# An attention block with split fp32 operands: the value product in two passes, and the softmax denominators from GpSimd

## Chip, core and metric

One NeuronCore of a Trainium2 chip runs the whole program; the other cores are idle. The metric is the device time of one execution in microseconds (us), the median of the runs shown. The engines are TensorE (PE, with its weight loads as PEld), VectorE (DVE), ScalarE (ACT), GpSimd (POOL) and the queue of SyncE (SP), which issues all DMAs of this kernel.

## What is computed

Sixteen images of 512 channels and 1024 pixels (tokens) pass through a multi-head attention with a residual, and then through a channel gate. Cut to what matters:

```
qkv  = xt @ W_qkv + b_qkv                   # xt: 1024 tokens x 512 channels, 8 heads of 64
attn = softmax(q @ k.T * 64 ** -0.5)        # per head, 1024 x 1024
res  = (attn @ v) @ W_out + b_out + xt
y    = relu6(w_fuse @ relu6(w_guide @ mean(res)) normalised by bn_*)
out  = res + y[:, :, None, None]
```

All of it is float32 and must come out nearly as exact as float32. TensorE multiplies in a rounded format (fp32r), so each operand is split: a rounded high part, and a low part, which is the value minus its high part. A product a*b is then a_hi*b_hi + a_hi*b_lo + a_lo*b_hi, three passes over TensorE.

## The kernel before

The five engine programs are written out by hand, each in its own order, and meet at semaphores; the order of the work is set by small tables of numbers (`QK_AT`, `OUT_AT`, `MAX_FROM`, `POOL_LO`, `DEN_AT`, ...) that `beside(h, u)` and the engines' `attention` loops read. A batch (an image) has 8 heads; a head has 16 units `u`, that is two halves of the queries (512 each) by 8 tiles of 128 keys. One unit is a step `g`. In a step:

- PE writes the scores of one key tile against 512 queries to one of three PSUM banks `ps_s` (`scores`, L902 and L903). It needs the bank to be free, which is when `p_raw` of step g-3 was written.
- ACT reads the bank twice: exp into `p_hi` (L531, rounded) and exp into `p_raw` (L539, full). `p_raw` has three buffers and waits for the `p_lo` of step g-3.
- DVE, in 12 of 16 units, or POOL, in the 4 units of `POOL_LO`, subtracts: `p_lo = p_raw - p_hi` (`p_low`, L707; POOL L451).
- PE accumulates the values of step g-LAG, LAG being 3, in `ps_o` (`values`): v_hi*p_hi (L918), v_lo*p_hi (L919), v_hi*p_lo (L925). `v_hi` carries a column of ones for each head, so a 65th output row of `ps_o` is the sum of p, the softmax denominator.

Beside the steps, for the head that follows: the q and k projections in two blocks of 12 matmuls (`qk`, at u = 0 and 3), whose high parts ACT takes from `ps_p` (L490, L492) and whose low parts DVE takes (L649, L653); and the row maxima, 16 matmuls of 512 columns (`row_max`, L875) into two banks `ps_m`, each reduced by DVE (L668), with a small second reduction (L674). The negated maxima become a row of the scores' second operand through a transpose (L881) and SP's DMAs. For the heads done: ACT copies the denominator row (L515), SP spreads it over partitions by DMA, DVE takes the reciprocal (L694), SP brings it back through DRAM as a broadcast, and DVE multiplies (`normalise`, L698) from `ps_o` into `res`, which also frees `ps_o`. Every two heads `res` is split (ACT L521, POOL L439), and the output projection adds to `acc` (PE L842, DVE L687). Between two batches lies the seam: q and k of head 0 and all of v for the next batch (96 matmuls), together with the last steps of the old one. The image of the next batch is loaded and split in heads 6 and 7 (ACT L483, POOL L434). Heads 0 and 1 also carry the last output projection, the gate and the store of the batch before (L771).

Each engine works through its own list strictly in order. VectorE's list in one unit is: the subtraction of the step before, then the maximum, the output addition, the reciprocal and the normalisation, whichever fall on that unit; at u = 1 and 4 the low parts of q and k come too.

Of the kernel before, what the change touches and what calls it, by code (L numbers as in the profile page):

```python
# [91 lines left out]
def lo_done(g):  # L92

    pool = g % UNITS in POOL_LO
    return pool, sum((i % UNITS in POOL_LO) == pool for i in range(g + 1))


LO_POOL = HEADS * len(POOL_LO)
LO_DVE = STEPS - LO_POOL
# [955 lines left out]
```

## Time and profile before

| what | value |
|---|---|
| device time, three runs | 4617.95, 4623.86, 4632.59 us; median 4623.86 |
| span of the profiled execution, first to last instruction | 4597.6 us |
| its own device time | not listed apart; the lowest run is 20.4 us above the span, the median 26.3 us |
| batches | 16, nearly alike; the stretch from one to the next in the middle of the run is 286.0 us |
| matmul instructions | 18984 |
| PSUM | 8 banks of 512 float32 columns: 3 scores, 2 values, 2 maxima, 1 shared |

A busy share in the page is the union of the instructions' times on an engine. Matmuls overlap one another in the pipeline, so their pace is read from their starts, not from their lengths; instructions of VectorE and ScalarE overlap a little as well, so there too the step from start to start tells what one costs in a row of them.

### The profile page before, as it was taken

How to read it: one execution, taken by the hardware profiler on the slowest of the kernel's cores; microseconds unless marked ns; L12 is line 12 of the kernel's file. 1: busy time of each engine (PE TensorE's matmuls, PEld its weight loads, DVE VectorE, ACT ScalarE, POOL GpSimd, SP SyncE). 2: the span in 40 equal slices, each digit the busy share in tenths (PEclk: the TensorE clock that was granted, in tenths of full speed). 3: DMA queues.
4: the chain of work that ended last, by engine and by line, in shares of the span. 5: the costliest groups of instructions: out<-in, count | busy, mean ns of one | idle time of the engine just before them, and what ended most of it. 6: DMA issues, size and time to landing. Idle time of an engine off the chain costs nothing.

```text
span 4597.6 us, 72732 instructions
## 1 busy us (share of the span) xinstructions
PE 4454.5 (97%) x18984; PEld 3495.5 (76%) x18984; DVE 3466.6 (75%) x5841; ACT 2945.0 (64%) x5513; POOL 1138.6 (25%) x777
## 2 busy tenths in 40 slices
PE   7999999999999999999999999999999999999998
PEld 6777777777777777777777777777777777777776
DVE  5877877678677776877878777777777777777786
ACT  5766756667566675766757567566675666657565
POOL 2222312223122231222312223122231222312222
PEclk9999999999999999999999999999999999999998
DMA  2112111121111211112111121111212112111121
GB/s 75 44 40 62 39 46 41 40 60 40 53 34 40 59 44 56 28 40 60 42 59 27 39 63 41 59 28 38 62 43 59 29 36 62 41 58 35 32 62 38
DMA packets 179955, 213.09 MB, mean 46 GB/s; under 512 B 95408, under 2 KB 96944, under 8 KB 179504
## 3 DMA queue, kind: packets, MB, share of 16 engines
q1 hardware_dynamic: 179504, 207.74, 17.2%
q8 instruction: 202, 3.31, 0.3%
q14 instruction: 249, 2.04, 0.2%
HBM read 105.40 MB, written 34.08 MB: 30 GB/s over the span
## 4 chain that ended last, share of the span: by engine, by line
PE 80%; DVE 6%; issue 6%; DMA 5%; ACT 1%; POOL 0%; SPq 0%; DVEq 0%; ACTq 0%; POOLq 0%
PE ps_p L842 22%; PE ps_m L875 9%; PE ps_o L918 8%; PE ps_o L925 8%; PE ps_o L919 8%; PE ps_s L902 8%; PE ps_s L903 8%; PE ps_s L842 8%; DMA res<-rcp_dram 3%; DVE top_half L668 2%; DMA rcp_dram<-rcp_sp 2%; DVE p_lo L707 2%; PE ps_p L881 1%; DVE acc L771 1%; DVE k_low L653 1%
## 5 line engine op out<-in xcount | busy, mean ns | idle before, releaser
L668 DVE TENSOR_REDUCE top_half<-ps_m 128x1 f32<-128x512 f32 x2048 | 1383.7, 685 | 450.7 <-PE ps_m L875 438.7
L531 ACT ACTIVATE p_hi<-ps_s 128x512 fp32r<-128x512 f32 x2048 | 1223.6, 597 | 630.0 <-PE ps_s L903 607.4
L451 POOL TENSOR_TENSOR p_lo<-p_raw,p_hi 128x512 fp32r<-128x512 f32 x512 | 781.8, 1527 | 2219.7 <-ACT p_raw L539 2217.0
L539 ACT ACTIVATE p_raw<-ps_s 128x512 f32<-128x512 f32 x2048 | 1218.7, 595 | 20.3 <-DVE p_lo L707 20.3
L707 DVE TENSOR_TENSOR p_lo<-p_raw,p_hi 128x512 fp32r<-128x512 f32 x1536 | 1130.6, 738 | 66.3 <-issue 34.2
L902 PE MATMUL ps_s<-q_both,k_twice 128*128 128x512 f32 x2048 | 831.6, 406 | 51.4 <-issue 50.5
L918 PE MATMUL ps_o<-p_hi,v_hi 128*128 128x512 f32 x2048 | 815.3, 398 | 20.6 <-DVE res L698 20.6
L925 PE MATMUL ps_o<-p_lo,v_hi 128*128 128x512 f32 x2048 | 817.1, 399 | 7.3 <-DVE p_lo L707 7.2
L875 PE MATMUL ps_m<-k_twice,q_both 128*128 128x512 f32 x2048 | 807.5, 402 | 6.4 <-DVE top_half L668 3.6
L903 PE MATMUL ps_s<-q_shift,k_low 65*128 65x512 f32 x2048 | 813.4, 397 | 0.0
L919 PE MATMUL ps_o<-p_hi,v_lo 128*128 128x512 f32 x2048 | 809.9, 395 | 0.0
L490 ACT ACTIVATE q_both<-ps_p,b_qk 64x512 fp32r<-64x512 f32 x256 | 175.3, 685 | 575.1 <-PE ps_p L842 575.1
L875 PEld LDWEIGHTS ps_m<-k_twice,q_both 128*128 128x128 f32 x2048 | 384.6, 188 | 151.4 <-DVE top_half L668 68.8
L902 PEld LDWEIGHTS ps_s<-q_both,k_twice 128*128 128x128 f32 x2048 | 386.0, 188 | 142.4 <-issue 62.6
L918 PEld LDWEIGHTS ps_o<-p_hi,v_hi 128*128 128x128 f32 x2048 | 390.2, 191 | 118.3 <-DVE res L698 32.2
L925 PEld LDWEIGHTS ps_o<-p_lo,v_hi 128*128 128x128 f32 x2048 | 386.3, 189 | 116.9 <-DVE p_lo L707 27.8
L919 PEld LDWEIGHTS ps_o<-p_hi,v_lo 128*128 128x128 f32 x2048 | 390.6, 191 | 89.5
L842 PE MATMUL ps_p<-x_hi,wqkv_hi 128*128 128x512 f32 x1024 | 416.1, 406 | 33.2 <-DVE wqkv_lo L613 27.3
L903 PEld LDWEIGHTS ps_s<-q_shift,k_low 65*128 65x128 f32 x2048 | 387.0, 189 | 74.8
L439 POOL TENSOR_TENSOR res_lo<-res,res_hi 128x512 fp32r<-128x512 f32 x128 | 165.7, 1294 | 1056.1 <-ACT res_hi L521 1056.1
L842 PE MATMUL ps_p<-x_lo,wqkv_hi 128*128 128x512 f32 x1024 | 407.1, 398 | 0.0
L842 PE MATMUL ps_p<-x_hi,wqkv_lo 128*128 128x512 f32 x1024 | 405.1, 396 | 0.0
(91 smaller groups left out, 4567.1 us busy)
## 6 DMA issues: line engine op xcount, KB each, us to landing
acc<-in_x_dram SPq DMA_DIRECT2D x66, 512.0 KB, 4.8
k_twice<-k_twice SPq DMA_DIRECT2D x256, 128.0 KB, 2.2
q_shift<-q_both SPq DMA_DIRECT2D x256, 128.0 KB
res<-rcp_dram SPq DMA_DIRECT2D x256, 128.0 KB, 3.2
out_dram<-acc SPq DMA_DIRECT2D x64, 512.0 KB, 2.9
x_raw<-in_x_dram SPq DMA_DIRECT2D x120, 256.0 KB, 3.1
q_shift<-top_row SPq DMA_DIRECT2D x256, 2.0 KB
den_sp<-den_rows SPq DMA_DIRECT2D x256, 2.0 KB, 2.0
```

The costliest lines, as they stand in the source:

```text
L451: nc.gpsimd.tensor_tensor(out=p_lo[:, g % LO_BUFS, :], in0=p_raw[:, g % RAW_BUFS, :], in1=p_hi[:, g % HI_BUFS, :].bitcast(F32), op=ALU.sub ...
L531: nc.scalar.activation(p_hi[:, g % HI_BUFS, :], ps_s[:, g % SCORE_BANKS, :], ACT.Exp, scale=SCALE).then_inc(p_hi_done, 1)
L539: nc.scalar.activation(p_raw[:, g % RAW_BUFS, :], ps_s[:, g % SCORE_BANKS, :], ACT.Exp, scale=SCALE).then_inc(p_raw_done, 1)
L668: nc.vector.tensor_reduce(out=top_half[:, h % 2, qt, kh:kh + 1], in_=ps_m[:, i % 2, :], op=ALU.max, axis=AX_X).then_inc(max_done, 1)
L707: nc.vector.tensor_tensor(out=p_lo[:, g % LO_BUFS, :], in0=p_raw[:, g % RAW_BUFS, :], in1=p_hi[:, g % HI_BUFS, :].bitcast(F32), op=ALU.sub ...
L842: done = mm(to, a, c, start=(i == 0), stop=(i == n - 1))
L875: mm(ps_m[:, i % 2, :], q_both[:, h % 2, qt * P:(qt + 1) * P], k_twice[:, h % 2, half_cols[kh]], start=True, stop=True).then_inc(max_ps, 1)
L902: mm(to, k_twice[:, h % 2, keys], q_both[:, h % 2, half_cols[half]], start=True, stop=False)
L903: mm(to, k_low[0:DK + 1, h % 2, keys], q_shift[0:DK + 1, half, :], start=False, stop=True).then_inc(score_ps, 1)
L918: mm(to, v_hi[:, kt, cols], p_hi[:, g % HI_BUFS, :], start=(kt == 0), stop=False)
L919: mm(to, v_lo[:, kt, cols], p_hi[:, g % HI_BUFS, :], start=False, stop=False)
L925: mm(to, v_hi[:, kt, cols], p_lo[:, g % LO_BUFS, :], start=False, stop=(kt == KT - 1)).then_inc(pv_ps, 1)
```

## The change

- **Values in two passes.** `v_hi` and `v_lo` lie side by side in one tile `vv`, 64 columns each. One matmul with `p_hi` (L992 of the changed kernel) gives v_hi*p_hi in the upper 64 rows of `ps_o` and v_lo*p_hi in the lower; one with `p_lo` (L994) adds v_hi*p_lo and v_lo*p_lo. The third pass of each step goes: 2048 matmuls. The two halves of `ps_o` must now be added: ACT copies the lower one to `side` (`bottom`), DVE adds it to the upper one into `res` (`join`, L758), 256 times each. `normalise` (L763) now multiplies `res` by `side`, both in SBUF; `join`, not `normalise`, frees `ps_o`.
- **Denominators from GpSimd.** The column of ones is gone. POOL adds the eight `p_raw` of each half (`add`, L457, 7 times a half, 1792 in all) in `p_sum`; ACT and POOL split the sum (`split_sum`, 256 times on each), PE multiplies both parts by a matrix of ones (`den`, L1000 and L1001, 512 matmuls), and ACT copies one row (`den`). `p_raw` of step g now waits for both the subtraction and the addition of step g-3.
- **All subtractions on VectorE.** The 512 `p_lo` of POOL go to DVE (L770).
- **Maxima over two banks.** Both matmuls of a query tile are issued together, and one DVE reduction (L729) reads both banks: 1024 reductions of 1024 columns for 2048 of 512, and the 256 small ones go. The next tile's matmuls wait for the reduction before.
- **Other moves.** LAG is 2 instead of 3, `p_hi` has 3 buffers instead of 4, `x_raw` one instead of two, and each x chunk is loaded in the tables' `X_LOAD_AT` two to four units ahead of its use. The low part of every second x chunk goes from POOL to DVE. The denominators' chain has other units (`DEN_AT`, `RCP_AT`, `NORM_AT`, `JOIN_AT`), and the seam's list is rewritten.

The core of the diff:

```diff
-LAG = 3
-SCORE_BANKS, HI_BUFS, LO_BUFS, RAW_BUFS = 3, 4, 3, 3
+ADDS = KT - 1
+LAG = 2
+SCORE_BANKS, HI_BUFS, LO_BUFS, RAW_BUFS = 3, 3, 3, 3
...
-POOL_LO = (4, 7, 10, 13)
-DEN_AT, RCP_AT, NORM_AT, RES_AT = (11, 3), (13, 5), (0, 8), (1, 9)
+MAX_AT = {6: 0, 8: 1, 9: 2, 10: 3, 13: 4, 15: 5}
+MAX_LATE_AT = {1: 6, 3: 7}
+SUM_SPLIT_AT = (10, 2)
+BOTTOM_AT, JOIN_AT = (13, 2), (14, 3)
+DEN_AT, RCP_AT, NORM_AT, RES_AT = (13, 6), (15, 8), (3, 12), (4, 13)
...
+            def add(b, g):
+                h, u = divmod(g, UNITS)
+                half, kt = divmod(u, KT)
+                pool.wait_ge(p_raw_done, n_step(b, g))
+                if kt > 1:
+                    pool.wait_ge(p_added, n_add(b, add_of(g) - 1))
+                so_far = p_raw[:, (g - 1) % RAW_BUFS, :] if kt == 1 else p_sum[:, half, :]
+                nc.gpsimd.tensor_tensor(out=p_sum[:, half, :], in0=so_far, in1=p_raw[:, g % RAW_BUFS, :],
+                                        op=ALU.add).then_inc(p_added, 1)
...
                     if g >= RAW_BUFS:
-                        by_pool, n = lo_done(g - RAW_BUFS)
...
+                        act.wait_ge(p_lo_done, n_step(b, g - RAW_BUFS))
+                        act.wait_ge(p_added, n_add(b, add_of(g - RAW_BUFS)))
...
             def row_max(b, h, i):
...
+                nc.vector.tensor_reduce(out=top[:, h % 2, i:i + 1], in_=ps_m[:, :, :],
+                                        op=ALU.max, axis=AX_XY).then_inc(max_done, 1)
...
+                nc.vector.tensor_tensor(out=res[rows(h), half, :], in0=ps_o[0:DK, half, :], in1=side[rows(h + 1), :],
+                                        op=ALU.add).then_inc(join_done, 1)
...
-                nc.vector.tensor_tensor(out=res[rows(h), half, :], in0=ps_o[rows(h), half, :],
-                                        in1=res[rows(h), half, :], op=ALU.mult).then_inc(norm_done, 1)
+                nc.vector.tensor_tensor(out=res[rows(h), half, :], in0=res[rows(h), half, :],
+                                        in1=side[rows(h), :], op=ALU.mult).then_inc(norm_done, 1)
...
-                mm(to, v_hi[:, kt, cols], p_hi[:, g % HI_BUFS, :], start=(kt == 0), stop=False)
-                mm(to, v_lo[:, kt, cols], p_hi[:, g % HI_BUFS, :], start=False, stop=False)
...
-                mm(to, v_hi[:, kt, cols], p_lo[:, g % LO_BUFS, :], start=False, stop=(kt == KT - 1)).then_inc(pv_ps, 1)
+                mm(to, vv[:, kt, h, :], p_hi[:, g % HI_BUFS, :], start=(kt == 0), stop=False)
+                pe.wait_ge(p_lo_done, n_step(b, g))
+                mm(to, vv[:, kt, h, :], p_lo[:, g % LO_BUFS, :], start=False, stop=(kt == KT - 1)).then_inc(pv_ps, 1)
```

Three places show how the lists changed. On VectorE, in the last units of head 5 (a register operation stands ahead of most instructions and costs next to nothing), before:

```order
L668 TENSOR_REDUCE top_half<-ps_m 128x1
L707 TENSOR_TENSOR p_lo<-p_raw,p_hi 128x512
L667 REGISTER_ALU
L668 TENSOR_REDUCE top_half<-ps_m 128x1
L693 REGISTER_ALU
L694 RECIPROCAL rcp_sp<-den_sp 128x4
L680 REGISTER_ALU
L687 TENSOR_TENSOR acc<-ps_p,acc 128x512
L667 REGISTER_ALU
L668 TENSOR_REDUCE top_half<-ps_m 128x1
L707 TENSOR_TENSOR p_lo<-p_raw,p_hi 128x512
```

and in the changed kernel, units 12 to 15 of the same head:

```order
L770 TENSOR_TENSOR p_lo<-p_raw,p_hi 128x512
L763 TENSOR_TENSOR res<-res,side 64x512
L767 REGISTER_ALU
L770 TENSOR_TENSOR p_lo<-p_raw,p_hi 128x512
L728 REGISTER_ALU
L729 TENSOR_REDUCE top<-ps_m 128x1
L767 REGISTER_ALU
L770 TENSOR_TENSOR p_lo<-p_raw,p_hi 128x512
L758 TENSOR_TENSOR res<-ps_o,side 64x512
L767 REGISTER_ALU
L770 TENSOR_TENSOR p_lo<-p_raw,p_hi 128x512
```

The subtraction (`p_lo`) now stands in every unit, the reductions (`top`) in fewer, and the product into `res` has both inputs in SBUF and stands between two subtractions.

On GpSimd, a whole head before (`p_lo` at u = 4, 7, 10 and 13, then a split of `res`):

```order
L451 TENSOR_TENSOR p_lo<-p_raw,p_hi 128x512
L448 REGISTER_ALU
L451 TENSOR_TENSOR p_lo<-p_raw,p_hi 128x512
L448 REGISTER_ALU
L451 TENSOR_TENSOR p_lo<-p_raw,p_hi 128x512
L448 REGISTER_ALU
L451 TENSOR_TENSOR p_lo<-p_raw,p_hi 128x512
L438 REGISTER_ALU
L439 TENSOR_TENSOR res_lo<-res,res_hi 128x512
```

and in the changed kernel units 11 to 14 of one head:

```order
L453 REGISTER_ALU
L455 REGISTER_ALU
L457 TENSOR_TENSOR p_sum<-p_sum,p_raw 128x512
L453 REGISTER_ALU
L455 REGISTER_ALU
L457 TENSOR_TENSOR p_sum<-p_sum,p_raw 128x512
L453 REGISTER_ALU
L455 REGISTER_ALU
L457 TENSOR_TENSOR p_sum<-p_sum,p_raw 128x512
L453 REGISTER_ALU
L455 REGISTER_ALU
L457 TENSOR_TENSOR p_sum<-p_sum,p_raw 128x512
```

GpSimd goes from 4 instructions in a head, with a split of `res` here and there, to 16 or more: an addition in each unit but u = 0 and 8, two splits of the sum, and the same splits of `res`.

On TensorE, unit 3 up to the second q/k block, before:

```order
L902 MATMUL ps_s<-q_both,k_twice 128x512 [waits p_raw_done]
L903 MATMUL ps_s<-q_shift,k_low 128x512
L918 MATMUL ps_o<-p_hi,v_hi 128x512 [waits p_hi_done,norm_done]
L919 MATMUL ps_o<-p_hi,v_lo 128x512
L924 REGISTER_ALU
L925 MATMUL ps_o<-p_lo,v_hi 128x512 [waits p_lo_dve]
L932 REGISTER_ALU
L842 MATMUL ps_p<-x_hi,wqkv_hi 128x512 [waits qk_lo_done]
```

and in the changed kernel:

```order
L978 MATMUL ps_s<-q_both,k_twice 128x512 [waits p_raw_done]
L979 MATMUL ps_s<-q_shift,k_low 128x512
L991 REGISTER_ALU
L992 MATMUL ps_o<-p_hi,vv 128x512 [waits p_hi_done]
L994 MATMUL ps_o<-p_lo,vv 128x512 [waits p_lo_done]
L1008 REGISTER_ALU
L915 MATMUL ps_p<-x_hi,wqkv_hi 128x512 [waits qk_lo_done]
```

The values ahead of the block are those of step g-3 before and those of step g-2 now, in two passes; the block stands behind their wait for `p_lo` in both.

## Rows read from the trace of the kernel before

**Rows 1.** The page: busy time of the engines; the granted TensorE clock.
```profile
PE 4454.5 (97%) x18984; PEld 3495.5 (76%) x18984; DVE 3466.6 (75%) x5841; ACT 2945.0 (64%) x5513; POOL 1138.6 (25%) x777
...
PEclk9999999999999999999999999999999999999998
```

**Rows 2.** By stretch: heads 0, 1, 2, 5, 6, 7, seam.
```profile
core 0: us, PE busy (x) PEld busy (x) DVE busy (x) ACT busy (x) POOL busy (x), PEclk, DMA share, GB/s
2330.87:2364.30 33.43, 32.47 (x138) 25.12 (x137) 28.16 (x54) 20.89 (x40) 5.16 (x4) 1.00 0.08 17
2364.30:2399.69 35.39, 31.29 (x139) 23.89 (x138) 28.25 (x51) 21.55 (x41) 7.12 (x4) 1.00 0.30 99
2399.69:2432.53 32.84, 32.74 (x134) 25.94 (x135) 24.03 (x41) 22.02 (x42) 8.54 (x6) 0.95 0.24 74
...
2494.93:2526.13 31.20, 31.18 (x135) 24.71 (x134) 24.95 (x43) 21.34 (x41) 6.13 (x4) 1.00 0.13 27
2526.13:2558.55 32.42, 32.10 (x135) 24.39 (x134) 26.12 (x42) 24.09 (x47) 14.37 (x10) 1.00 0.23 58
2558.55:2584.47 25.92, 23.36 (x97) 17.43 (x96) 16.97 (x28) 19.88 (x39) 11.06 (x9) 1.00 0.25 57
2584.47:2616.89 32.42, 32.42 (x144) 26.66 (x143) 17.10 (x28) 9.79 (x18) 2.59 (x2) 1.00 0.10 21
sum 286.02, PE 277.94 PEld 217.48 DVE 215.75 ACT 183.26 POOL 69.67; mean PE 30.88 PEld 24.16 DVE 23.97 ACT 20.36 POOL 7.74
```

**Rows 3.** TensorE in order of time: start us, length us, instruction.
```profile
...
2526.13 0.40 PE L902 MATMUL ps_s<-q_both,k_twice 128*128 128x512 f32 x1
2526.37 0.39 PE L903 MATMUL ps_s<-q_shift,k_low 65*128 65x512 f32 x1
...
```

**Rows 4.** Groups by line: busy us, mean ns, idle before and releaser.
```profile
L668 DVE TENSOR_REDUCE top_half<-ps_m 128x1 f32<-128x512 f32 x2048 | 1383.7, 685 | 450.7 <-PE ps_m L875 438.7
L707 DVE TENSOR_TENSOR p_lo<-p_raw,p_hi 128x512 fp32r<-128x512 f32 x1536 | 1130.6, 738 | 66.3 <-issue 34.2 <-ACT p_raw L539 21.1
L919 PE MATMUL ps_o<-p_hi,v_lo 128*128 128x512 f32 x2048 | 809.9, 395 | 0.0
L451 POOL TENSOR_TENSOR p_lo<-p_raw,p_hi 128x512 fp32r<-128x512 f32 x512 | 781.8, 1527 | 2219.7 <-ACT p_raw L539 2217.0 <-PE ps_o L925 1.8
L687 DVE TENSOR_TENSOR acc<-ps_p,acc 128x512 f32<-128x512 f32 x384 | 264.2, 688 | 79.6 <-PE ps_p L842 74.7
L653 DVE SCALAR_TENSOR_TENSOR k_low<-ps_p,b_qk,k_twice 64x512 fp32r<-64x512 f32 x256 | 193.4, 756 | 3.7
L521 ACT ACTIVATE res_hi<-res 128x512 fp32r<-128x512 f32 x128 | 81.0, 633 | 55.9 <-DVE res L698 54.0
L613 DVE TENSOR_TENSOR wqkv_lo<-p_raw,wqkv_hi 128x1536 fp32r<-128x1536 f32 x1 | 1.8, 1759 | 3.9 <-ACT wqkv_hi L578 3.9
```

**Rows 5.** VectorE in order of time, q/k blocks in head 5.
```profile
...
2499.24 0.69 DVE L668 TENSOR_REDUCE top_half<-ps_m 128x1 f32<-128x512 f32 x1 [2.63 <-PE ps_m L875]
...
2506.14 0.69 DVE L668 TENSOR_REDUCE top_half<-ps_m 128x1 f32<-128x512 f32 x1 [0.62 <-PE ps_m L875]
2507.33 0.74 DVE L649 SCALAR_TENSOR_TENSOR q_both<-ps_p,b_qk,q_both 64x512 fp32r<-64x512 f32 x1 [0.50 <-ACT k_twice L492]
```

**Rows 6.** VectorE from 2391.5 us, in order of time.
```profile
2392.21 0.68 DVE L707 TENSOR_TENSOR p_lo<-p_raw,p_hi 128x512 fp32r<-128x512 f32 x1
2392.81 0.68 DVE L668 TENSOR_REDUCE top_half<-ps_m 128x1 f32<-128x512 f32 x1
2393.41 1.17 DVE L707 TENSOR_TENSOR p_lo<-p_raw,p_hi 128x512 fp32r<-128x512 f32 x1
```

**Rows 7.** GpSimd in the same stretch.
```profile
2392.26 1.78 POOL L451 TENSOR_TENSOR p_lo<-p_raw,p_hi 128x512 fp32r<-128x512 f32 x1 [1.77 <-ACT p_raw L539]
```

**Rows 8.** VectorE from 2343 us.
```profile
2343.43 1.53 DVE L707 TENSOR_TENSOR p_lo<-p_raw,p_hi 128x512 fp32r<-128x512 f32 x1
```

**Rows 9.** GpSimd in the same stretch.
```profile
2343.12 1.29 POOL L451 TENSOR_TENSOR p_lo<-p_raw,p_hi 128x512 fp32r<-128x512 f32 x1 [16.14 <-ACT p_raw L539]
```

More of the change, by code:

```diff
@@ L75, in beside @@
         items.append(("shift", h + 1, 0))
+    if u == DEN_AT[0]:
+        items.append(("den", h, 0))
+    if u == DEN_AT[1] and h:
+        items.append(("den", h - 1, 1))
     return items
@@ L89, with add_of @@
 TAIL = [i for h in range(2) for u in range(UNITS) for i in tail(h, u)]
[L92 to L99, printed above, removed]
+def add_of(g):
+    h, u = divmod(g, UNITS)
+    half, kt = divmod(u, KT)
+    return (2 * h + half) * ADDS + max(kt, 1) - 1
 def attention_block_kernel(nc, x, w_qkv, b_qkv, w_out, b_out, w_guide, w_fuse, gamma, beta, mean, var, out):
@@ L342, in spread_rcp @@
                 sp.wait_ge(rcp_out, n_head_half_dma(b, i))
-                sp.dma_start(res[rows(h), half, :], rcp_dram[half].partition_broadcast(DK)).then_inc(rcp_in, 16)
+                sp.dma_start(side[rows(h), :], rcp_dram[half].partition_broadcast(DK)).then_inc(rcp_in, 16)
             def store(b, m):
@@ L441, in split_res, with attention @@
                                         op=ALU.subtract).then_inc(res_lo_done, 1)
-            def attention(b, first, end, has_next):
+            def attention(b, first, end, prev, has_next):
                 chunk = 0
@@ L446, in attention @@
                     h, u = divmod(g, UNITS)
-                    if lo_done(g)[0]:
-                        pool.wait_ge(p_raw_done, n_step(b, g))
-                        if g >= LO_BUFS:
-                            pool.wait_ge(pv_ps, n_step(b, g - LO_BUFS))
-                        nc.gpsimd.tensor_tensor(out=p_lo[:, g % LO_BUFS, :], in0=p_raw[:, g % RAW_BUFS, :],
-                                                in1=p_hi[:, g % HI_BUFS, :].bitcast(F32),
-                                                op=ALU.subtract).then_inc(p_lo_pool, 1)
+                    if u % KT:
+                        add(b, g)
+                    if u == SUM_SPLIT_AT[0]:
+                        split_sum(b, h, 0)
+                    if u == SUM_SPLIT_AT[1] and h:
+                        split_sum(b, h - 1, 1)
                     if h and h % 2 == 0 and u in RES_AT:
@@ L737, in attention @@
                         normalise(b, h - 1, NORM_AT.index(u))
+                    if u == JOIN_AT[0]:
+                        join(b, h, 0, prev)
+                    if u == JOIN_AT[1] and h:
+                        join(b, h - 1, 1, prev)
+                    if has_next and h in X_AT and u in X_AT[h]:
+                        if chunk % 2:
+                            split_x(b + 1, chunk // 2)
+                        chunk += 1
                 if end == STEPS:
@@ L1012, in _ @@
                 values(BATCH - 1, g, True)
+            shared(("den", HEADS - 1, 1), BATCH - 1)
             def bank_free(i):
```

313 lines of the change are left out of this document (178 added, 135 removed).

## Prediction

> **What bounds the kernel now.** I read the page first, then the stretches of one batch, then TensorE in order of time, and last the two engines that the change loads. The page has PE busy for 97% of the span at a granted clock in the top digit throughout, DVE for 75%, POOL for 25% [rows 1]. Busy PE is the union of overlapping matmuls, so the pace has to come from starts: they are 0.23 to 0.24 us apart [rows 3], and a steady head takes 31.20 us for 135 matmuls, 0.231 each, with PE busy for 31.18 of it [rows 2]. So heads 2 to 5 run at the pace of TensorE and only there does a matmul less pay in full. Heads 0 and 1 are longer than their PE work (35.39 us against 31.29 busy), as is head 7 (25.92 against 23.36); the seam, 32.42 us, is all PE [rows 2]. VectorE is not far behind: 24.95 of 31.20 us in a steady head, 28.2 us in heads 0 and 1 [rows 2]. Part of its idle time is of its own making: it stands 2.63, 0.62 and 0.50 us, 3.75 us a head, with a maximum or a low part that comes behind a q/k block in PE's list [rows 5].
>
> **The change, part by part.** *TensorE.* The third pass goes, 2048 matmuls (L919) [rows 4], and 512 come for the denominators: 1536 less, at 0.231 us 355 us. A steady head has 135 - 16 + 4 = 123 matmuls, 28.4 us. That is the gain if PE stays the bound.
>
> *VectorE.* Back to back, an operation of 512 columns costs 0.60 us from start to start [rows 6]. A reduction of 1024 columns is not in the trace. Below, the slope between 512 columns (0.68 us) and 1536 (1.76 us) [rows 4, 6] is 1.05 ns a column, so 0.60 + 0.54 = 1.14 us; above, it is two of the present ones, 1.20. I take 1.14, since one instruction saves a start. A steady head then has 16 subtractions (9.6), 8 reductions (9.1), 4 low parts of q and k at 0.76 [rows 4] (3.0), 4 output additions (2.4), 2 joins and 2 normalisations at 0.60 (2.4), small ones 0.2: 26.7 us. The same prices give 24.0 for the head as it is, where 24.95 was measured, so I add 0.9: **27.6 us**, 2.65 more than now. The saving on maxima (16 x 0.60 against 8 x 1.14) is only 0.5 us; four more subtractions and two joins cost 3.6. The joins read PSUM and one SBUF tile like the present output additions, so 0.60 is taken, 0.76 is the upper end.
>
> *GpSimd.* An undisturbed subtraction there takes 1.29 us [rows 9]; an addition of the same shape is taken at that too. 14 additions, 2 splits of the sum and on the mean one split of `res` are 17 instructions, 22 us a head: it fits, by itself. ScalarE gets two splits of 0.63 [rows 4] and two copies of about the same, 21.34 + 2.5 = 24 us a head: it fits too.
>
> *The port that both share.* The mean of `p_lo` on POOL is 1527 ns, though an undisturbed one takes 1.29 [rows 4, 9]. Two encounters show why. DVE's subtraction ends at 2392.89; the one on POOL, begun at 2392.26, ends at 2394.04, 1.15 us after that end; and the next on DVE, begun at 2393.41, ends at 2394.58, 0.54 us after POOL's end [rows 6, 7]. In the other order, POOL runs from 2343.12 to 2344.41, and DVE's subtraction, begun at 2343.43, stands until then and ends 0.55 us later, after 1.53 us instead of 0.68 [rows 8, 9]. Meanwhile the reduction at 2392.81, which reads PSUM, is not held up [rows 6]. So two operations that both read two SBUF tiles exclude each other: about 1.15 us for one of GpSimd's, 0.55 for one of VectorE's, 1.70 for the pair. Now that happens in a quarter of the steps. After the change, each step has one of either.
>
> A head then asks for 17 x 1.15 + 18 x 0.55 (16 subtractions and 2 normalisations, whose inputs both move to SBUF) = 19.6 + 9.9 = 29.5 us of the port: already more than TensorE's 28.4. While GpSimd holds it VectorE can only do work off the port: 27.6 - 18 x 0.60 = 16.8 us, and its 3.75 us of standing. That is 20.5 us against the 19.6 that GpSimd needs: it would fit if every addition fell beside such work. The list does not allow that. At u = 7, 11 and 14 only one 0.60 us operation stands between two subtractions, which leaves 0.55 us of waiting each, 1.65 a head; six pairs have nothing between them, and each addition that lands there costs VectorE 1.15. Below, the wait is nothing; above, it is 1.65 + 4 x 1.15 = 6.3, if the four additions that the q/k blocks would cover fall there. I take **2.0 us**, near the list's own 1.65. The additions can't run far ahead or behind: `p_raw` has three buffers and now waits for both readers.
>
> The Trainium skill (SBUF: State Buffer, Who interferes with whom) says the same of two SBUF inputs against a GpSimd operation that reads SBUF, and that the one that issues first has the port for its whole instruction; the rows show the loser done 1.15 or 0.55 us after the winner, less than the whole. What the whole would give is the third rival.
>
> *The shorter lag.* The q/k block at u = 3 now stands behind the `p_lo` of two steps earlier, not three, so the 3.75 us that VectorE stands behind the blocks stay; at most one subtraction (0.60) more for each block, 4.95; at least nothing, if VectorE is late anyway. I keep 3.75.
>
> *What moves without a price.* The denominators' chain has six units from `den` to `normalise`, some 12 us, and PE no longer waits for it, as `join` frees `ps_o`: it hides as long as GpSimd's split of the sum is on time; if not, PE waits up to 1.3 us at u = 13. SP's list has the same transfers; the x chunks have one buffer, and a load waits for the split before it. Eight of them a batch, three units ahead, hide; late by a unit they would cost up to 2 us each.
>
> **The sum.** A steady head: 27.6 + 3.75 + 2.0 = **33.3 us**, against 31.20. Heads 0, 1 and 6 have 28.16, 28.25 and 26.12 us of VectorE now; with 2.65 more (and a split of x, 0.6, in head 6), and the same 5.75: 36.5, 36.6, 35.1. Head 7 has little other VectorE work, so the port bounds it: 18 x 1.15 + 21 x 0.55 = 32.3, less what runs over into the seam, 31. The seam loses five matmuls: 31.4. The batch: 36.5 + 36.6 + 4 x 33.3 + 35.1 + 31 + 31.4 = 303.8 us against 286.0 [rows 2], 17.8 more; times 16, 285. From the profiled span of 4597.6 that is 4883, and with the 26 us by which the median lies above it, **4905 us**, 6% slower. A measurement of this kernel tells about 0.3% from no change.
>
> **Rivals.** *TensorE stays the bound* (the other side). The additions fall beside the reductions and the low parts, where 20.5 us of cover stand against 19.6, and VectorE catches up behind the blocks. Then 355 us go: 4270 us. For it: three buffers of `p_raw` give two steps of play, and VectorE's 27.6 is under 28.4. Against it: the cover has to be used to 96%, with both lists in a fixed order. It decides at the point where waits and standing together fall below 0.8 us a head.
>
> *The port waits hide, the standing stays.* A head is 27.6 + 3.75 = 31.4, as now; head 7 about 24.5: the batch is 283, the time 4580, hardly faster. It decides at a wait under 0.3 us a head.
>
> *The port is held for whole instructions and is the bound:* 17 x 1.29 + 18 x 0.68 = 34.2 a steady head, 37.5 in head 7: the batch is 314, the time 5070. With the wait at its upper end, 6.3, the time would be near 5390. For it: mean lengths of 1527 and 738 ns already [rows 4]; against it: the 1.15 and 0.55 us of the two encounters [rows 6 to 9].
>
> That the change does not save the pass is not a rival: the list of PE shows it.
>
> **Chances.** The forecast and the third rival lie between 4640 and 5180 with 0.60 and above with 0.10. Waits hidden, around 4580: 0.17, of which 0.05 is no change. TensorE bound, 4270 to 4450: 0.13. So faster 0.26, same 0.05, slower 0.69. The range runs from 4420, halfway to a TensorE bound, to 5180, a wait of 4.5 us a head; about 0.1 is left out on each side.
>
> **What would show it.** Right: PE's busy share falls well under 90%, DVE's goes above 80%, POOL's to 70% or more; additions on POOL average clearly above 1.29 us and subtractions on DVE above 0.74; steady heads take 32 to 35 us, head 7 about 31; PE waits for `p_lo` on DVE. Wrong: additions near 1.29 us with PE busy as now, or a steady head near 28.4; a reduction of two banks far from 1.14 us; PE waiting for something else, such as the split of the sum.

## The result, and the profile after

The changed kernel takes 6401.37 us (median of four runs, 6397.06 to 6405.85) against 4623.85: 1.385 times as long, interval 1.3828 to 1.3871. The sign of the forecast was right; its size, 4905 us, and the range, up to 5180, were far off: the kernel became slower by some 1777 us, not by 281. The profiled span is 6400.5 us.

The page of the changed kernel, busy time by engine and granted clock, to be set against [rows 1]:

```profile
PE 4940.2 (77%) x17448; PEld 3579.4 (56%) x17448; DVE 4770.3 (75%) x5393; ACT 3285.9 (51%) x6025; POOL 3243.2 (51%) x2248
...
PEclk9988888888888888988889888898888888888888
```

TensorE has the 1536 matmuls less that the change promised, and yet more busy time (4940 against 4454 us). No engine is above 77%, so none is kept at its limit by its own work. The clock line has fallen from 9s to 8s: the mean granted clock is 0.877. The clock has two levels, 2.4 and 1.2 GHz, so this mean stands for 2 x (1 - 0.877) x 6400, some 1570 us of the span, at the lower one; in the kernel before, at 0.99, it is about 90.

One batch in the middle of the run, in the columns of [rows 2]: heads 0, 1, 4, 5, 6 and 7 and the seam (cut at the last step's scores, a little earlier than there, so head 7 and the seam are compared as a sum).

```profile
core 0: us, PE busy (x) PEld busy (x) DVE busy (x) ACT busy (x) POOL busy (x), PEclk, DMA share, GB/s
3234.07:3277.49 43.42, 36.97 (x129) 26.94 (x128) 32.47 (x42) 22.05 (x41) 19.15 (x14) 0.85 0.06 13
3277.49:3331.54 54.05, 36.48 (x127) 25.48 (x126) 39.85 (x51) 23.93 (x44) 25.75 (x18) 0.82 0.27 84
...
3424.06:3467.99 43.94, 33.84 (x123) 23.95 (x122) 35.93 (x39) 25.13 (x46) 24.42 (x18) 0.92 0.09 19
3467.99:3512.32 44.32, 33.57 (x123) 24.23 (x122) 35.55 (x39) 24.04 (x44) 23.37 (x17) 0.92 0.08 19
3512.32:3556.89 44.57, 33.81 (x123) 23.93 (x122) 36.11 (x40) 26.51 (x49) 26.76 (x19) 0.92 0.14 36
3556.89:3594.71 37.82, 25.17 (x82) 17.00 (x81) 30.12 (x31) 21.84 (x42) 26.09 (x18) 0.87 0.20 46
3594.71:3636.67 41.96, 36.38 (x144) 28.42 (x143) 21.35 (x27) 12.08 (x21) 7.46 (x6) 0.91 0.07 17
sum 402.60, PE 308.11 PEld 221.73 DVE 300.06 ACT 204.65 POOL 202.94; mean PE 34.23 PEld 24.64 DVE 33.34 ACT 22.74 POOL 22.55
```

The loss is in every part of the batch: 402.6 us for 286.0. Head 4 (the third row) has its 123 matmuls as forecast, but takes 43.94 us instead of 33.3; VectorE is busy for 35.93 of them and stands for 8.0, TensorE is busy for 33.84 and stands for 10.1.

The groups by line that answer to [rows 4]:

```profile
L770 DVE TENSOR_TENSOR p_lo<-p_raw,p_hi 128x512 fp32r<-128x512 f32 x2048 | 2242.7, 1114 | 143.5 <-ACT p_raw L585 87.7 <-issue 34.7 <-PE ps_o L994 6.2
L457 POOL TENSOR_TENSOR p_sum<-p_sum,p_raw 128x512 f32<-128x512 f32 x1536 | 2242.2, 1460 | 1492.9 <-ACT p_raw L585 1452.3
L729 DVE TENSOR_REDUCE top<-ps_m 128x1 f32<-128x1024 f32 x1024 | 1247.0, 1218 | 612.2 <-PE ps_m L950 608.1
...
L994 PE MATMUL ps_o<-p_lo,vv 128*128 128x512 f32 x2048 | 1001.9, 489 | 1140.8 <-DVE p_lo L770 1134.8
...
L763 DVE TENSOR_TENSOR res<-res,side 64x512 f32<-64x512 f32 x256 | 266.6, 1042 | 7.1 <-DMA side<-rcp_dram 3.1
L758 DVE TENSOR_TENSOR res<-ps_o,side 64x512 f32<-64x512 f32 x256 | 175.0, 684 | 9.9 <-ACT side L553 2.1
```

A subtraction that took 738 ns takes 1114, while the join, which reads one tile of SBUF and one bank of PSUM, takes 684, like the output additions before (688, [rows 4]). TensorE stands 1134.8 us ahead of its second values pass, for `p_lo`; VectorE stands 608.1 us ahead of a maximum, for TensorE. Each waits for the other. In the kernel before, the pass with `p_lo` waited for 7.2 us in the whole run:

```profile
L925 PE MATMUL ps_o<-p_lo,v_hi 128*128 128x512 f32 x2048 | 817.1, 399 | 7.3 <-DVE p_lo L707 7.2
```

How that goes round is seen in head 4. First TensorE in order of time (start, length, instruction, idle time before it), then VectorE:

```profile
3430.53 0.40 PE L992 MATMUL ps_o<-p_hi,vv 128*128 128x512 f32 x1
3433.73 0.50 PE L994 MATMUL ps_o<-p_lo,vv 128*128 128x512 f32 x1 [2.80 <-DVE p_lo L770]
3434.06 0.40 PE L915 MATMUL ps_p<-x_hi,wqkv_hi 128*128 128x512 f32 x1
...
3435.29 0.63 PE L915 MATMUL ps_p<-x_lo,wqkv_hi 128*128 128x512 f32 x1
3435.72 0.63 PE L915 MATMUL ps_p<-x_hi,wqkv_lo 128*128 128x512 f32 x1
...
3438.39 0.63 PE L950 MATMUL ps_m<-k_twice,q_both 128*128 128x512 f32 x2
...
3440.24 0.39 PE L992 MATMUL ps_o<-p_hi,vv 128*128 128x512 f32 x1
3444.33 0.50 PE L994 MATMUL ps_o<-p_lo,vv 128*128 128x512 f32 x1 [3.70 <-DVE p_lo L770]
```

```profile
3429.36 0.74 DVE L712 SCALAR_TENSOR_TENSOR q_both<-ps_p,b_qk,q_both 64x512 fp32r<-64x512 f32 x1 [2.17 <-ACT k_twice L521]
...
3430.91 1.23 DVE L729 TENSOR_REDUCE top<-ps_m 128x1 f32<-128x1024 f32 x1
3432.16 3.20 DVE L770 TENSOR_TENSOR p_lo<-p_raw,p_hi 128x512 fp32r<-128x512 f32 x2
3439.06 1.22 DVE L729 TENSOR_REDUCE top<-ps_m 128x1 f32<-128x1024 f32 x1 [3.69 <-PE ps_m L950]
3440.31 0.69 DVE L763 TENSOR_TENSOR res<-res,side 64x512 f32<-64x512 f32 x1
3441.03 0.69 DVE L758 TENSOR_TENSOR res<-ps_o,side 64x512 f32<-64x512 f32 x1
3441.64 0.73 DVE L712 SCALAR_TENSOR_TENSOR q_both<-ps_p,b_qk,q_both 64x512 fp32r<-64x512 f32 x1
3442.39 0.76 DVE L716 SCALAR_TENSOR_TENSOR k_low<-ps_p,b_qk,k_twice 64x512 fp32r<-64x512 f32 x1
3443.18 3.38 DVE L770 TENSOR_TENSOR p_lo<-p_raw,p_hi 128x512 fp32r<-128x512 f32 x3
3447.70 1.22 DVE L729 TENSOR_REDUCE top<-ps_m 128x1 f32<-128x1024 f32 x1 [1.14 <-PE ps_m L950]
...
3450.21 0.69 DVE L741 TENSOR_TENSOR acc<-ps_p,acc 128x512 f32<-128x512 f32 x1 [0.69 <-PE ps_p L915]
...
3453.34 1.72 DVE L770 TENSOR_TENSOR p_lo<-p_raw,p_hi 128x512 fp32r<-128x512 f32 x1
...
3461.19 1.67 DVE L763 TENSOR_TENSOR res<-res,side 64x512 f32<-64x512 f32 x1
```

In unit 3 TensorE stands 2.80 us for the `p_lo` of two steps earlier. On VectorE that lies behind the low halves of the first block, which stood 2.17 us for ScalarE's part, and behind a maximum, and it shares the port with the additions (two subtractions take 3.20 us). Then most of the 12 matmuls of the q/k block start 0.43 us apart instead of 0.23, and the block takes 4.33 us from 3434.06 to the maximum's matmuls, instead of 2.77. VectorE stands 3.69 us for that maximum, and from its start to the next `p_lo` lie another 4.1 us: the maximum, normalising, join and the low halves of the block. So TensorE stands another 3.70 us, and the clock falls again. The four waits of VectorE shown, 2.17, 3.69, 1.14 and 0.69 us, are 7.7 of the 8.0 us for which it stands in this head. By stretch, first the wait, then the block, the second wait and what follows it:

```profile
3430.53:3433.73 3.20, 0.40 (x3) 0.01 (x1) 3.14 (x4) 3.13 (x6) 3.12 (x3) 1.00 0.33 78
3433.73:3438.39 4.66, 4.66 (x13) 3.68 (x14) 1.63 (x1) 0.07 (x1) 2.77 (x2) 0.63 0.00 0
3440.24:3444.33 4.09, 0.39 (x2) 0.00 (x0) 3.98 (x7) 2.44 (x5) 3.09 (x3) 1.00 0.14 32
3444.33:3448.30 3.97, 3.97 (x11) 2.78 (x11) 2.83 (x3) 1.35 (x3) 2.33 (x2) 0.57 0.02 5
```

The granted clock (the column before the DMA share) falls behind both waits: 0.63 and 0.57, the mean of stretches that lie mostly at half.

### The profile page after: what moved, and what is told of

It is laid out like the page before. It is cut to its first block, busy times and chain, and to the rows that moved or that the text cites. A ratio compares the mean times of both kernels' runs of the same rounds, so it can differ in the third digit from the quotient of the medians.

```text
span 6400.5 us, 74806 instructions
## 1 busy us (share of the span) xinstructions
PE 4940.2 (77%) x17448; PEld 3579.4 (56%) x17448; DVE 4770.3 (75%) x5393; ACT 3285.9 (51%) x6025; POOL 3243.2 (51%) x2248
## 4 chain that ended last, share of the span: by engine, by line
PE 43%; DVE 29%; issue 19%; DMA 4%; ACT 3%; DVEq 1%; SPq 1%; ACTq 0%; POOL 0%; POOLq 0%
PE ps_p L915 17%; DVE p_lo L770 15%; DVE top L729 7%; PE ps_o L994 6%; PE ps_s L915 6%; PE ps_m L950 5%; DMA x_raw<-in_x_dram 3%; PE ps_s L978 2%; PE ps_s L979 2%; PE ps_o L992 2%; DVE k_low L716 2%; DVE res L763 2%; DVE q_both L712 1%; ACT k_twice L521 1%; DMA rcp_dram<-rcp_sp 1%
## 5 line engine op out<-in xcount | busy, mean ns | idle before, releaser
L457 POOL TENSOR_TENSOR p_sum<-p_sum,p_raw 128x512 f32<-128x512 f32 x1536 | 2242.2, 1460 | 1492.9 <-ACT p_raw L585 1452.3
L770 DVE TENSOR_TENSOR p_lo<-p_raw,p_hi 128x512 fp32r<-128x512 f32 x2048 | 2242.7, 1114 | 143.5 <-ACT p_raw L585 87.7
L994 PE MATMUL ps_o<-p_lo,vv 128*128 128x512 f32 x2048 | 1001.9, 489 | 1140.8 <-DVE p_lo L770 1134.8
L729 DVE TENSOR_REDUCE top<-ps_m 128x1 f32<-128x1024 f32 x1024 | 1247.0, 1218 | 612.2 <-PE ps_m L950 608.1
L994 PEld LDWEIGHTS ps_o<-p_lo,vv 128*128 128x128 f32 x2048 | 430.9, 210 | 1603.4 <-DVE p_lo L770 1542.9
L585 ACT ACTIVATE p_raw<-ps_s 128x512 f32<-128x512 f32 x2048 | 1220.5, 596 | 0.0
L457 POOL TENSOR_TENSOR p_sum<-p_raw 128x512 f32<-128x512 f32 x256 | 362.8, 1417 | 1152.4 <-ACT p_raw L585 1152.4
L992 PE MATMUL ps_o<-p_hi,vv 128*128 128x512 f32 x2048 | 879.2, 429 | 34.3 <-ACT p_hi L580 34.3
L992 PEld LDWEIGHTS ps_o<-p_hi,vv 128*128 128x128 f32 x2048 | 427.1, 209 | 144.4 <-ACT p_hi L580 43.9
L462 POOL TENSOR_TENSOR sum_lo<-p_sum,sum_hi 128x512 fp32r<-128x512 f32 x256 | 400.7, 1565 | 200.9 <-ACT sum_hi L543 200.9
L712 DVE SCALAR_TENSOR_TENSOR q_both<-ps_p,b_qk,q_both 64x512 fp32r<-64x512 f32 x256 | 190.1, 742 | 418.1 <-ACT k_twice L521 416.0
```

What stands on the lines that cost most here:

```text
L457: nc.gpsimd.tensor_tensor(out=p_sum[:, half, :], in0=so_far, in1=p_raw[:, g % RAW_BUFS, :], op=ALU.add).then_inc(p_added, 1)
L462: nc.gpsimd.tensor_tensor(out=sum_lo[:, :], in0=p_sum[:, half, :], in1=sum_hi[:, :].bitcast(F32), op=ALU.subtract).then_inc(sum_lo_done, 1)
L585: nc.scalar.activation(p_raw[:, g % RAW_BUFS, :], ps_s[:, g % SCORE_BANKS, :], ACT.Exp, scale=SCALE).then_inc(p_raw_done, 1)
L729: nc.vector.tensor_reduce(out=top[:, h % 2, i:i + 1], in_=ps_m[:, :, :], op=ALU.max, axis=AX_XY).then_inc(max_done, 1)
L770: nc.vector.tensor_tensor(out=p_lo[:, g % LO_BUFS, :], in0=p_raw[:, g % RAW_BUFS, :], in1=p_hi[:, g % HI_BUFS, :].bitcast(F32), op=ALU.sub ...
L992: mm(to, vv[:, kt, h, :], p_hi[:, g % HI_BUFS, :], start=(kt == 0), stop=False)
```

## The experiments

Four causes stood against each other: the **port** that GpSimd's additions and VectorE's subtractions share; the **lag** of two steps, with the order around the q/k blocks; TensorE's **clock** after idle time; and the single buffer of the **x loads**. The rival to all of them was the prediction's own model, that **VectorE's work** bounds a head. Each run is one execution, beside one of the kernel before on the same chip (4610 to 4626 us). The last column, the time at the lower clock, is worked out from the mean clock as above.

| run | us | against 6401 | clock | us at half |
|---|---|---|---|---|
| e1 short additions | 5940 | -461 | 0.887 | 1342 |
| e2 lag 3 | 5799 | -602 | 0.902 | 1136 |
| e3 late maximum first | 6366 | -35 | 0.881 | 1515 |
| e4 filler in two gaps | 6164 | -237 | 0.927 | 900 |
| e5 lag 3 and short additions | 5175 | -1227 | 0.932 | 704 |
| e6 lag 3, other order | 6083 | -319 | 0.907 | 1131 |
| e7 e6 and short additions | 5254 | -1148 | 0.954 | 483 |
| g1 no x loads | 6306 | -96 | 0.878 | 1538 |
| g2 half maxima | 5859 | -543 | 0.902 | 1148 |
| g3 e5 with filler | 5061 | -1340 | 0.960 | 405 |
| h1 g1, g2 and g3 together | 4709 | -1692 | 0.985 | 141 |
| f1 the kernel before, lag 2 | 4959 | (+348 on 4610) | 0.990 | 99 |

**e1, short additions.** GpSimd's additions cover 32 of the 512 columns; the denominators lack the rest.

```diff
-                so_far = p_raw[:, (g - 1) % RAW_BUFS, :] if kt == 1 else p_sum[:, half, :]
-                nc.gpsimd.tensor_tensor(out=p_sum[:, half, :], in0=so_far, in1=p_raw[:, g % RAW_BUFS, :],
+                so_far = p_raw[:, (g - 1) % RAW_BUFS, 0:32] if kt == 1 else p_sum[:, half, 0:32]
+                nc.gpsimd.tensor_tensor(out=p_sum[:, half, 0:32], in0=so_far, in1=p_raw[:, g % RAW_BUFS, 0:32],
```

> Leaves out 15/16 of the denominator sums: each GpSimd addition covers 32 of 512 columns, everything else stays. Theory A (the shared port: subtractions on VectorE average 1114 ns instead of 683, some 7 us a head, and that starts the rest): subtractions back near 0.69 us, a steady head 31 to 35 us instead of 44.5, 4700 to 5100 us in all. Theory B (lag 2 and the order around the q/k blocks): the heads keep at least 39 us, 5700 us or more. Theory C (TensorE's clock, halved for 1573 us of the span, is what makes it so long, whatever starts the idle time): goes with A here, the clock back above 0.95 only if the waits go.

5940 us. The groups by line of e1, and its head 4:

```profile
L770 DVE TENSOR_TENSOR p_lo<-p_raw,p_hi 128x512 fp32r<-128x512 f32 x2048 | 1517.6, 759 | 252.3 <-ACT p_raw L585 179.0 <-issue 57.6 <-PE ps_o L994 5.0
...
L994 PE MATMUL ps_o<-p_lo,vv 128*128 128x512 f32 x2048 | 950.5, 464 | 854.6 <-DVE p_lo L770 851.6
...
L763 DVE TENSOR_TENSOR res<-res,side 64x512 f32<-64x512 f32 x256 | 175.6, 686 | 7.8 <-DMA side<-rcp_dram 3.9
...
3177.23:3216.35 39.11, 32.01 (x123) 24.11 (x122) 28.30 (x39) 24.53 (x46) 9.47 (x18) 0.91 0.10 21
```

The subtraction falls from 1114 to 759 ns and the normalising from 1042 to 686, the length of the join: 2048 x 355 + 256 x 356 ns = 818 us of VectorE's time came with the length of the additions: the port. That the additions also hold the `p_raw` buffers is no rival, since ScalarE has 0.0 us of idle time ahead of `p_raw` (L585) in the changed kernel. Only 461 us come off the kernel, since VectorE then stands longer, 2010 us of the span instead of 1630, and TensorE still waits 851.6 us for `p_lo`. The port is a cause, not the whole.

**e2, lag 3.** The lag of the kernel before, with its fourth `p_hi` buffer; the gate's first weights lie in the tile of its second, so the gate comes out wrong, here and in the kernels built on this one.

```diff
-LAG = 2
-SCORE_BANKS, HI_BUFS, LO_BUFS, RAW_BUFS = 3, 3, 3, 3
+LAG = 3
+SCORE_BANKS, HI_BUFS, LO_BUFS, RAW_BUFS = 3, 4, 3, 3
...
-SEAM = [("qk", 0), ("pv", STEPS - 2), ("v", 0), ...
+SEAM = [("qk", 0), ("pv", STEPS - 3), ("pv", STEPS - 2), ("v", 0), ...
```

> LAG 3 and four p_hi buffers again, as before the change; the gate's two transposed weights share one tile for want of memory, so the gate's values are wrong. Theory A: the port is as contended as before, less than 3% gained, 6200 us or more. Theory B: TensorE no longer stands for the subtraction of two steps ago (some 21 us a head of loads and matmuls waiting now, wait counted twice in part): a steady head 36 to 40 us, 5300 to 5800 us.

5799 us. The busy times of e2, and what its TensorE waits for (us, times, longest):

```profile
PE 4659.4 (80%) x17448; PEld 3451.9 (60%) x17448; DVE 4739.9 (82%) x5393; ACT 3281.8 (57%) x6025; POOL 3343.5 (58%) x2248
...
PE ps_p L957 <- DVE k_low L716: 347.1, 112, 3.3
...
PE ps_o L994 <- DVE p_lo L770: 203.2, 213, 3.1
```

The waits for `p_lo` shrink from 1134.8 to 203.2 us. VectorE is busy for as long as before (4740 against 4770 us), so nearly all of the gain is time for which it stood. The shift of unit 5 is late instead, since VectorE takes normalising and join ahead of the low halves.

**f1, the kernel before with lag 2**: the same constant turned the other way, from 3 to 2, and one values step less in the seam's list.

> The kernel before with a lag of 2 instead of 3 and nothing else changed (its seam has two values steps instead of three, the outputs are right). If the lag costs by itself, because the third step covers the q/k blocks: about 7 blocks of two a batch lose 1 us each at least, 4740 to 5000 us, with new waits of TensorE's values for p_lo. If the lag is dear only together with the maxima over two banks and the q/k blocks, whose long pieces delay the subtractions: 4620 to 4680.

4959 us against 4610. The waits of its TensorE for `p_lo`:

```profile
PEld ps_o L925 <- DVE p_lo L707: 537.2, 539, 2.5
PE ps_o L925 <- DVE p_lo L707: 324.0, 322, 2.0
```

The lag by itself, with four `p_hi` buffers as before, costs 348 us where GpSimd's additions and the two-bank maxima are absent. The mean clock stays at 0.99, with waits of up to 2.5 us.

**e5, both**: the edits of e1 and e2.

> Lag 3 (with a fourth p_hi buffer) and the short additions of e1 together; the gate's tile and the denominators are wrong as in those two. If the waits for the shared port and the two-step lag cost separately, the gains add up: 6401 - 461 - 602 = 5338 us. If both lead to the same late p_lo, so that one cure is enough, the time is no better than e2's by more than 100 us: 5700 to 5800. If the two amplify each other (a late p_lo stops TensorE, the granted clock falls, the next block is longer still), it falls below the sum: 5000 to 5250, with under 600 us of the span at a granted clock of 0.5.

5175 us: 1227 less, where 461 and 602 make 1063. The two cures together are worth 163 us more than apart.

**e3, e6, e7, the order around the blocks.** e3 puts the late maximum of unit 3 ahead of the q/k block in TensorE's list:

```diff
+    if u in MAX_LATE_AT:
+        items.append(("max", h, MAX_LATE_AT[u]))
...
-    if u in MAX_LATE_AT:
-        items.append(("max", h, MAX_LATE_AT[u]))
```

> In TensorE's list the late maximum of units 1 and 3 stands ahead of the q/k block of unit 3 instead of behind it. VectorE's 3.7 us of standing there should go. Theory B: 2.0 to 3.7 us a head, 6400 to 5950-6170 us. Theory A: under 2%, above 6270 us, since the subtraction behind it waits for GpSimd anyway.

6366 us, next to nothing: VectorE's waits for maxima fall from 608.1 to 106.8 us, but those for ScalarE's half of the block ahead of the low halves rise from 416.0 to 717.8, and TensorE waits for `p_lo` as before, 1109.1 us. Some 199 us less standing of VectorE are worth 35 us, so that standing is not by itself the price. e6 adds that to e2 and moves join, normalising and the residual's split behind the low halves:

```diff
-BOTTOM_AT, JOIN_AT = (13, 2), (14, 3)
-DEN_AT, RCP_AT, NORM_AT, RES_AT = (13, 6), (15, 8), (3, 12), (4, 13)
+BOTTOM_AT, JOIN_AT = (13, 2), (14, 5)
+DEN_AT, RCP_AT, NORM_AT, RES_AT = (13, 6), (15, 8), (5, 12), (6, 13)
```

> Lag 3, the late maximum of unit 3 ahead of the q/k block in TensorE's list, and normalising, joining and the residual's halves two units later, behind the low halves of k, so that the shift of unit 5 no longer waits for them; additions whole; the gate's tile is wrong as in e2. The wait of e2 (TensorE's shift for the low half of k, 347 us) should go: if it was a place of its own, 5799 - 347 = 5450 us. If VectorE's queue is the bound whatever its order, it moves to another wait and the time stays 5750 to 5850.

> e6 with the short additions. If the port, the lag and the order are three prices of their own: 5338 - 347 = 4990 us. If TensorE's stream is then unbroken and is the bound again, as the rival of the prediction had it (the work of TensorE without waits), 4300 to 4600, under the kernel before. If VectorE is the bound whatever the order, 5300.

6083 and 5254 us: both slower than without the new order (5799, 5175). The wait of the shift did fall, from 347 to 138 us in e6, but those for `p_lo` (203 to 260 us) and for the maxima (151 to 262 us) rose. Neither forecast for e6 (5450, or 5750 to 5850) was met. e7 lies near the 5300 set down for VectorE as the bound, but VectorE is busy for 75% of its span. The idea that this order was a loss of its own is not borne out.

**e4 and g3, the clock.** Matmuls that nobody reads are put where TensorE stood: in e4 12 in unit 3 and 14 in unit 5 of heads 1 to 6, in g3 12 ahead of the shift of unit 5, on top of e5. The edit of e4, which stands between the scores and the values of a step:

```diff
+                    if u == 3 and 0 < h < HEADS - 1:
+                        free()
+                        for _ in range(12):
+                            mm(ps_p[:, :], ones[:, :], x_hi[:, 0, 0:HALF], start=True, stop=True)
+                    if u == 5 and 0 < h < HEADS - 1:
+                        pe.wait_ge(max_done, n_max(b, h * KT + 7))
+                        for _ in range(14):
+                            mm(ps_m[:, 0, :], ones[:, :], x_hi[:, 0, 0:HALF], start=True, stop=True)
```

> Fills TensorE's two long waits of a head (units 3 and 5, heads 1 to 6) with 12 and 14 matmuls whose results nobody reads, so that TensorE does not stand still there; all else as in the changed kernel. Theory C: the granted clock stays at full in most of these heads, the 3297 matmuls that start at half clock now fall by half or more, each worth 0.2 us: 5900 to 6150 us although work is added. Theories A and B alone: the waits stay as they are, 6350 to 6500 us.

> e5 (lag 3 and short additions) with 12 matmuls that nobody reads in unit 5 of heads 1 to 6, in the idle time ahead of the shift, 2.7 us of work a head. In e5, 703 us lie at a granted clock of 0.5, about 300 us lost. If the idle time at the shift is what lets the clock fall, the time at 0.5 drops under 400 us and the kernel gains 100 us or more although work was added: 5000 to 5080. If the clock falls for another reason, the filler costs its time where it does not lie in idle time: 5200 to 5300.

6164 us for 6401 and 5061 for 5175: with 2496 and 1152 matmuls more, 577 and 266 us of work at 0.231, the kernels are faster by 237 and 113 us. The time at half falls by 670 and 300 us. So the lower clock after the waits is a cost of its own. In e4 the wait for `p_lo` falls from 1134.8 to 558.0 us, but by no more than the filler itself fills, 577 us, so this does not show that TensorE's gaps became shorter. What does become shorter is VectorE's wait for the maxima behind the block, from 608.1 to 400.1 us: the slow block makes VectorE late.

**g1, no x loads.** x is loaded once and never again, so later batches compute with wrong data.

```diff
+            sp.dma_start(x_raw[:, :], x_v[0][:, 0, half_cols[0]]).then_inc(x_loaded, 16)
...
-                if j:
-                    sp.wait_ge(x_lo_pool if j % 2 else x_lo_dve, n_x_lo(b, (j - 1) // 2))
-                sp.dma_start(x_raw[:, :], x_v[b][:, j // 2, half_cols[j % 2]]).then_inc(x_loaded, 16)
+                return
...
-                    act.wait_ge(x_loaded, n_x_dma(b - 1, j))
+                    act.wait_ge(x_loaded, 16)
```

> The changed kernel with the loads of the next batch's x left out: x_raw is loaded once, ScalarE and the two subtractions work on that, so every batch after the first computes with wrong data. If the single x_raw buffer is on the path: ScalarE waits 155.7 us for it in the changed kernel, so 6401 - 156 = 6245 us or less, and head 7 falls from 37.9 to 35 or less. If the steps are late for other reasons anyway, it stays 6370 to 6400.

6306 us, about 6 us a batch. Head 7 of the same batch in g1 (37.82 us with the loads):

```profile
3503.10:3534.68 31.57, 23.52 (x82) 16.82 (x81) 28.81 (x31) 22.08 (x43) 27.03 (x18) 0.86 0.07 14
```

It is in head 7. The loads are on the path there, at less than the 156 us of ScalarE's waits for them. The run leaves out the loads altogether, so it doesn't tell the single buffer from the transfers.

**g2, half maxima.** Each maximum reads one of its two banks, so the softmax is shifted by the maximum of half the keys.

```diff
-                nc.vector.tensor_reduce(out=top[:, h % 2, i:i + 1], in_=ps_m[:, :, :],
-                                        op=ALU.max, axis=AX_XY).then_inc(max_done, 1)
+                nc.vector.tensor_reduce(out=top[:, h % 2, i:i + 1], in_=ps_m[:, 0, :],
+                                        op=ALU.max, axis=mybir.AxisListType.X).then_inc(max_done, 1)
```

> The changed kernel, but each maximum is read over the first of its two banks alone (512 columns instead of 1024), so the softmax is shifted by the maximum of half the keys. It takes 1024 x (1218 - 685) ns = 546 us of VectorE work away. If VectorE's work is what bounds a head, as the prediction's sum had it, all of that comes off: 5850 us. If the heads are bound by the chain around the q/k blocks, only the two maxima ahead of the blocks count: 2 x 0.53 us x 128 = 136 us, 6265. If the shorter maximum also frees the subtractions behind it and TensorE's clock falls less often, more than 546: 5500 to 5800.

5859 us, on the number that VectorE's work alone would give, but not by its mechanism. The page of g2:

```profile
PE 4688.1 (80%) x17448; PEld 3442.9 (59%) x17448; DVE 4266.9 (73%) x5393; ACT 3284.8 (56%) x6025; POOL 3307.6 (56%) x2248
```

VectorE is busy for 73% of the span, less than before the cut, and the time at half fell by some 420 us. If VectorE were the bound, it would have been busy throughout, before the cut and after. What the run shows is that each microsecond of VectorE's in this loop counts; it does not tell work from chain.

**h1, all together.**

> All the cures at once: lag 3, short additions and the filler ahead of the shift (g3, 5061 us), with the loads of the next x left out as in g1 and the maxima over one bank as in g2. If late steps of VectorE and what they do to TensorE's clock are all that stood between the kernel and TensorE's own work, it comes near the 4270 us of the prediction's second rival, at most 4400. If the cures only add up with what they still find (153 us of waits for x_raw, about 130 us of waits for the maxima in g3), 4750 to 4850, and what is left over TensorE's work lies in heads 0, 1, 7 and the seam, which none of them changes: a steady head 31 to 32, head 7 with its seam 66 or more against 57.3 in the kernel before.

4709 us, still above the kernel before, below the 4750 to 4850 of a plain sum and far from the 4400 at most of the other forecast. Head 4, head 7 and the seam of h1:

```profile
2519.98:2551.97 31.99, 31.43 (x135) 24.58 (x134) 25.71 (x38) 24.46 (x46) 9.36 (x18) 1.00 0.13 27
2616.12:2636.95 20.84, 19.64 (x82) 14.86 (x81) 18.29 (x29) 20.17 (x41) 13.35 (x18) 1.00 0.08 20
2636.95:2675.57 38.61, 34.13 (x146) 26.79 (x145) 18.09 (x29) 14.43 (x26) 6.42 (x8) 1.00 0.08 18
```

TensorE is busy for 31.43 of 31.99 us of a steady head, at full clock. Of its 135 matmuls 12 are filler, 2.8 us, which stands where TensorE would else have waited. The other 123 are 28.4 us at 0.231, as forecast, but no run has a head of that length: in e5, without the filler and with whole maxima, head 4 takes 33.67 us. Head 7 and the seam take 59.45 us together, against 58.34 before; the seam keeps 4.5 us of idle time that no cure touches.

## Why the prediction was wrong, point by point

**TensorE's saving: right as a count, met in no run as a time.** A steady head has 123 matmuls. Nearest to the 28.4 us comes h1, with 31.43 us busy less 2.8 of filler.

**VectorE's work, 27.6 us a head: nearly right.** With the port nearly free, VectorE is busy for 28.30 us of head 4 in e1 and for 28.36 in e5. A two-bank maximum takes 1.14 us from start to start when something follows at once (mean length 1218 ns), as taken.

**The port, 2.0 us a head: mis-sized.** 35.93 - 28.30 (e1) = 7.6 us in head 4, more than even the upper end, 6.3. "Near the list's own 1.65" counted three waits of 0.55 us and gave next to nothing to the six pairs with nothing between them. In head 4 some steps come in a bunch behind a stop, and both engines work them off back to back: two subtractions take 3.20 us where 1.28 would do at 0.60 from start to start, and three take 3.38 where 1.88 would. That is 3.4 of the 7.6 us. The rest lies on single operations between, up to 1.72 us for a subtraction and 1.67 for a normalising. How much of it would stay at an even pace no run shows. The Trainium skill (SBUF — State Buffer, Who interferes with whom) has an operation of VectorE with at most one SBUF input, outside its two-port modes, free of contention with GpSimd. The trace agrees: the join takes 684 ns beside the normalising at 1042, and e1 brings the latter to 686.

**"The shorter lag", 3.75 us of standing kept: the step that failed.** The text allowed 0.6 us more a block. In head 4 VectorE stands for 8.0 us, and TensorE for 10.1, where it stood for 0.02 before (31.20 us with 31.18 busy, [rows 2]). The error was to ask only how late VectorE would be for the block, and not what the third step had covered: TensorE's own wait for `p_lo` while VectorE is behind a block. f1 prices that at 348 us in the kernel before and e2 at 602 in the changed one. The rows could have told: in the kernel before, the low halves and late maxima already held VectorE up there [rows 5], while TensorE, three steps behind, waited for `p_lo` for only 7.2 us in the whole run.

Per steady head that closes the sum: 33.3 forecast, plus 5.6 (port), 4.3 (standing) and 0.8 (work) make 44.0; 43.94 is measured. It must close, as an engine is either busy or stands; what the parts cost is in the runs, where the lag (602 us) is dearer than the port (461). Beside this, the forecast's last addition is off by a little: 4597.6 + 285 + 26 is 4909, not 4905.

**TensorE's clock: no price at all.** Every matmul was put at 0.231 us, since the kernel before ran at 0.99. Behind the new waits it ran at half for some 1570 us, 0.43 us a start. e4 and g3 show that it matters; how much of the 1777 us it is by itself can't be separated, since it follows from the waits and makes VectorE late in its turn. The standing above has it inside. The Trainium skill (TensorE: Matmul & The Clock Gate, HAM oscillation — how this bites in real kernels) tells of a loop whose clock falls anew at each wait, there for a DMA. The rows of head 4 agree at both long waits (0.63 and 0.57), here for another engine.

**The x loads, "hide": missed.** g1: 6 us a batch, 0.75 us for each of the eight loads, less than the 2 us named for a late one. The 31 us forecast for head 7 is met only by g1, 31.57, with VectorE busy for 28.81 of it and GpSimd for 27.03.

**Heads 0, 1 and the seam: missed along with it.** Heads 0 and 1 take 97.5 us together where 73.1 were forecast; head 7 and seam 79.8 for 62.4. In h1 the latter sum is 59.45.

**The rivals.** TensorE as the bound needed waits and standing under 0.8 us a head; h1 comes nearest, with cures that leave work out and filler in the gap. Hidden port waits (4580) needed under 0.3 us; they are 7.6. The port as the bound (5070, near 5390 with the wait at its upper end) falls with e1: with the port nearly free the kernel still takes 5940. Of the signs named, additions over 1.29 us (1460 ns), subtractions over 0.74, PE's share under 90% (77%) and the waits for `p_lo` came as said; DVE above 80% and POOL above 70% did not, at 75% and 51%, nor did steady heads of 32 to 35 us. The two busy shares are the telling ones: the model had one engine at its limit, and the kernel has engines that wait for one another in turn. So the sign came out right without the mechanism as a whole: the port's cost was real, but VectorE at its limit was not.

**What stays open**: heads 0 and 1 (37.6 us for head 1 in the same batch of h1, against 35.39 before), the seam's remaining idle time, the share of the clock by itself, and why the order of e6 was worse. For these no run was made.

## What to carry to other kernels

A lag between two engines is cover; before shortening it, find the longest stretch in which the producer is busy with something else, and count the consumer's wait for it, not the producer's alone. When a change makes engines wait for one another, the terms no longer add: late steps bunch, bunched steps collide at a shared port, and TensorE can slow behind a gap (0.63 and 0.57 here) and make the next step late. A forecast for such a change needs a case in which several terms feed each other; if no engine is near its limit afterwards (77% at most here), look for a round of waits and not for a bound.
